# Expert routing in a Mamba2 and mixture-of-experts kernel: top-2 sums of the groups by pair sums on GpSimd and one maximum on VectorE

### Which function is being tuned?

```python
logits = x @ gate_w.T
scores = sigmoid(logits)
scores_for_choice = scores + gate_bias[None, :]
grp = scores_for_choice.reshape(T, NG, E // NG)                 # NG = 8, E = 64
group_scores = jnp.sum(jax.lax.top_k(grp, 2)[0], axis=-1)       # sum of the two largest of each group
_, gidx = jax.lax.top_k(group_scores, TOPK_GROUP)               # 4 groups stay
masked = jnp.where(emask > 0, scores_for_choice, 0.0)
_, topk_idx = jax.lax.top_k(masked, TOP_K)                      # 8 experts of a token
topk_w = scores[topk_idx] / (sum + 1e-20) * 2.5                 # weights, scattered into rw
routed = sum over experts of rw * (silu(x @ gw.T) * (x @ uw.T) @ dw.T)
```

### What does the change do?

VectorE's part up to the group scores (the bias add, ten maxima and minima, and a final sum: twelve instructions) goes. GpSimd, after its early low parts and before the low parts of the whole chunks, adds the bias and writes the 28 sums of two experts for each group and token tile, in seven instructions, one for each distance between the two. VectorE takes one maximum over the 28 sums. The routing pieces are placed anew. After the change VectorE does the products of half products 9 to 11 and of step 0 with no routing between them; then it takes one piece after the half product of each step from 1 on, and two in steps 3, 9 and 10, as far as any are left. Before, four pieces were taken after half product 9, two after 10, and two after each from step 0 on.

```diff
-PIECES = 2
+TWICE = (3, 9, 10)
...
-        t1h, t1l = cut(BT * NG, 4), cut(BT * NG, 4)
-        t2h, t2a, t2l, t2b = (cut(BT * NG, 2) for _ in range(4))
-        t3h, t3a, t3b, gs = (cut(BT * NG, 1) for _ in range(4))
+        pairs, gs = cut(BT * NG, EPG * (EPG - 1) // 2), cut(BT * NG, 1)
...
+        tree_link = sem("tree_link")
...
             rstd2(1)
             low_parts(LOWS[5])
 
+            def tree():
+
+                pt = pool.tensor_tensor
+                ch = choice.rearrange("p t (g e) -> p (t g) e", g=NG)
+                pool.wait_ge(rows_in, 16)
+                pool.wait_ge(scores_ready, 1)
+                pt(choice, scores, bc(rows[:, ROW_GB:ROW_GB + E], 1, BT), ALU.add).then_inc(tree_link, 1)
+                pool.wait_ge(tree_link, 1)
+                first = 0
+                for apart in range(1, EPG):
+                    n = EPG - apart
+                    ins = pt(pairs[:, :, first:first + n], ch[:, :, 0:n], ch[:, :, apart:EPG], ALU.add)
+                    first += n
+                ins.then_inc(tree_link, 1)
+
+            tree()
+
...
-                dve.wait_ge(scores_ready, 1)
-                step = routed(tt(choice[:, own, :], scores[:, own, :], bc(rows[:, ROW_GB:ROW_GB + E], 1, BT), ALU.add))
-                yield
-                dve.wait_ge(route_link, step)
-
-                tt(h1, ch[:, :, 0:4], ch[:, :, 4:8], ALU.max)
-                step = routed(tt(l1, ch[:, :, 0:4], ch[:, :, 4:8], ALU.min))
-                yield
-                dve.wait_ge(route_link, step)
-                tt(h2, h1[:, :, 0:2], h1[:, :, 2:4], ALU.max)
-                tt(m2, h1[:, :, 0:2], h1[:, :, 2:4], ALU.min)
-                step = routed(tt(k2, l1[:, :, 0:2], l1[:, :, 2:4], ALU.max))
...
-                step = routed(tt(g1, h3, k3, ALU.add))
+                g1 = gs.rearrange("p n o -> p (n o)")
+                g2 = g1.rearrange("p (t g) -> p t g", t=BT)
+
+                dve.wait_ge(tree_link, 2)
+                step = routed(dve.tensor_reduce(g1, pairs, X, ALU.max))
                 yield
                 dve.wait_ge(route_link, step)
...
-            half_hidden(9)
-            take(routing, 4)
-            half_hidden(10)
-            take(routing, 2)
-            half_hidden(11)
+            half_hiddens(9, SPLIT)
...
-                take(routing, PIECES)
+                take(routing, (e > 0) + (e in TWICE))
```

### Where does the old version spend its time?

One profiled execution on the slowest core, in us unless ns is written; L12 is line 12 of the kernel. 1 busy time (PEld: TensorE's weight loads), 2 busy tenths in 40 slices (PEclk: granted clock), 3 DMA queues, 4 the chain that ended last, 5 costly groups with the idle time before them and its releaser, 6 DMA issues.

```text
span 151.1 us, 2572 instructions; the slowest of 8 cores (147.0 to 151.1 us)
## 1 busy us (share of the span) xinstructions
PE 139.9 (93%) x717; PEld 114.7 (76%) x717; DVE 120.5 (80%) x278; ACT 97.6 (65%) x203; POOL 90.3 (60%) x128
## 2 busy tenths in 40 slices
PE   6749998999999798899999999999999999999991
PEld 4524785877989687788888888888888888888880
DVE  3570297775955849984899999999999999999962
ACT  0363977417736887446898686777877777767530
POOL 2468026354757660007665899977897778974250
PEclk9995999999999999999988889999999999999999
DMA  3584603030153343000410442513331200000002
GB/s 73 119 293 185 253 0 107 4 106 2 37 176 104 104 109 99 4 0 5 137 69 0 118 112 88 138 70 104 104 103 22 90 0 0 0 2 0 7 0 69
DMA packets 5726, 11.38 MB, mean 75 GB/s; under 512 B 1040, under 2 KB 2192, under 8 KB 5712
## 3 DMA queue, kind: packets, MB, share of 16 engines
q1 hardware_dynamic: 4976, 10.89, 24.1%
q10 hardware_dynamic: 736, 0.33, 0.9%
HBM read 10.95 MB, written 0.26 MB: 74 GB/s over the span
## 4 chain that ended last, share of the span: by engine, by line
PE 76%; DVE 10%; DMA 4%; ACT 4%; POOL 2%; ACTq 1%; issue 1%; DVEq 0%
PE bank L941 19%; PE bank L942 18%; PE bank L943 18%; PE bank L951 4%; DMA arena<-in_rows 4%; PE bank L952 3%; DVE arena L701 2%; PE bank L929 2%; PE bank L966 2%; PE bank L1012 1%; PE bank L978 1%; PE bank L1014 1%; ACT L524 1%; ACT L446 1%; PE bank L1013 1%
## 5 line engine op out<-in xcount | busy, mean ns | idle before, releaser
L358 POOL TENSOR_TENSOR w_lo<-w_stage,w_hi 128x384 fp32r<-128x384 f32 x46 | 46.2, 1014 | 36.3 <-ACT w_hi L431 36.3
L941 PE MATMUL bank<-x_hi,w_hi 128*128 128x512 f32 (+1 forms) x116 | 41.8, 360 | 1.4 <-DVE arena L701 1.4
L942 PE MATMUL bank<-x_hi,w_lo 128*128 128x512 f32 (+1 forms) x116 | 40.6, 350 | 0.0
L943 PE MATMUL bank<-x_lo,w_hi 128*128 128x512 f32 (+1 forms) x116 | 40.5, 349 | 0.0
L565 ACT ACTIVATE h_hi<-arena 128x512 fp32r<-128x512 f32 x46 | 28.9, 632 | 12.6 <-PE bank L943 12.5
L402 POOL TENSOR_TENSOR h_lo<-arena,h_hi 128x208 fp32r<-128x208 f32 x46 | 31.5, 696 | 7.6 <-ACT h_hi L565 7.5
L873 DVE TENSOR_TENSOR h_lo<-arena,h_hi 128x304 fp32r<-128x304 f32 x46 | 29.1, 656 | 0.3 <-ACT h_hi L565 0.3
L894 DVE TENSOR_TENSOR arena<-arena,bank 128x512 f32<-128x512 f32 x44 | 28.7, 675 | 0.0
L941 PEld LDWEIGHTS bank<-x_hi,w_hi 128*128 128x128 f32 x116 | 22.2, 192 | 5.2 <-DVE arena L701 2.0
L829 DVE TENSOR_TENSOR arena<-bank,arena 128x512 f32<-128x512 f32 x34 | 23.1, 680 | 2.4 <-PE bank L943 2.4
L560 ACT ACTIVATE arena<-bank 128x512 f32<-128x512 f32 x34 | 20.2, 594 | 6.5 <-PE bank L943 6.4
(11 more groups left out here) (154 smaller groups left out, 172.0 us busy)
## 6 DMA issues: line engine op xcount, KB each, us to landing
w_stage<-in_wall SPq DMA_DIRECT2D x23, 384.0 KB, 3.3
arena<-in_wc SPq DMA_DIRECT2D x3, 256.0 KB, 6.5
arena<-in_wc SPq DMA_DIRECT2D x1, 384.0 KB, 7.5
arena<-in_x SPq DMA_DIRECT2D x2, 64.0 KB, 2.4
arena<-in_x ACTq DMA_DIRECT2D x2, 64.0 KB, 2.8
arena<-in_wc SPq DMA_DIRECT2D x1, 128.0 KB, 5.5
arena<-in_mo SPq DMA_DIRECT2D x1, 128.0 KB, 7.4
out<-arena SPq DMA_DIRECT2D x1, 128.0 KB, 1.7
```

Of the source, the lines that this page charges most:

```text
L358: pool.tensor_tensor(w_lo[:, at], staged(i), w_hi[:, at].bitcast(F32), ALU.subtract).then_inc(wlo_ready, 1)
L941: pe.matmul(o, wk[0], hi, start=first, stop=False)
L942: pe.matmul(o, wk[1], hi, start=False, stop=False)
L943: return pe.matmul(o, wk[0], lo, start=False, stop=final)
```

### How long did it take before?

| what | value |
|---|---|
| time, median of 3 runs | 152.87 us (151.82 to 153.08) |
| profiled execution, its own time | 152.95 us |
| its span, slowest core | 151.1 us |
| span of the eight cores | 147.0 to 151.1 us |
| TensorE (PE) busy | 139.9 us, 93% |
| VectorE (DVE) busy | 120.5 us, 80% |
| ScalarE (ACT) busy | 97.6 us, 65% |
| GpSimd (POOL) busy | 90.3 us, 60% |
| PE in 60 to 70 us | 9.16 us of 10 |
| PE in each 10 us from 70 to 130 us | 10.00 us of 10 |
| granted PE clock in 80 to 90 us | 0.81 of full speed |
| chain that ended last | PE 76%, DVE 10%, DMA 4%, ACT 4% |

### Did it help?

The kernel now needs 0.69% less time.

| | before | after |
|---|---|---|
| time, median | 152.73 us (21 runs) | 151.66 us (21 runs) |
| ratio | | 0.9931, 95% interval 0.9907 to 0.9954 |
| profiled execution, its own time | 152.95 us | 150.71 us |
| its span, slowest core | 151.1 us | 148.5 us |
| spans of the cores | 147.0 to 151.1 us | 145.7 to 148.5 us |

What follows compares the result with a forecast made beforehand. TensorE, without gaps from 70 us on, bounds the kernel, so an earlier start moves the end equally. Of 1.4 us of waits some 0.4 remains: 152.87 - 1.0 = 151.9 us, range 150.6 to 153.3 us.

Steps and rivals of the forecast that it cites:

- TensorE's waits on VectorE: Between 56 and 68 us, TensorE's waits for VectorE to free banks: 1.4 us in three, of which some 0.4 remains.
- the long pieces ahead of products 19 and 20: Long routing pieces still standing before half products 19 and 20: the reason some 0.4 us of TensorE's waits remains.
- VectorE saves about 1.3 us: On VectorE, some 2.4 us of instructions removed and a maximum over 896 elements added, estimated at 1.1 us.
- GpSimd's time: Bias add and seven sums in GpSimd's idle time: 3.9 us, 55.9 to about 59.8; VectorE waits about 0.3 us.
- The slack behind the maximum: VectorE's maximum ends near 60.9 us, about 0.5 us ahead of the point where TensorE needs the next bank.
- The strongest way to the other side: GpSimd's strided sums take 6 us or more, VectorE frees banks 2 us later: about 154.0 us; no separate chance given.

### Why was the prediction right in the sum and wrong in the cause?

**The sum.** The forecast was 151.9 us, a gain of 1.0, from TensorE's waits on VectorE shrinking from 1.4 to 0.4 us. Measured were 151.66 us and a ratio of 0.9931 (0.9907 to 0.9954), a gain of 1.05. The stage from TensorE's last logits matmul to its transposes of the routing weights fell from 16.08 to 14.85 us, on all undisturbed cores alike. The total held, and so did its place; the terms did not, and that they gave the right total is luck. The listed waits fell from 1.4 to 0.5 us and 0.29 us of delay came in without being listed as a wait, which together is a gain of 0.6. The stage gained 1.23, because a stop costs more than its listed wait (0.59 listed, 0.86 lost by start times) and some late starts before were not listed either. And the 1.23 are a gain of 1.6 from the new places, for which the forecast had no term, less 0.37 us that the offload cost.

**The cause is the spacing of the routing pieces, not the work taken off VectorE.** The routing is cut into pieces that VectorE takes between its products. With only the pieces placed anew, one after most half products instead of two, and the old compare tree whole on VectorE, the kernel took 0.9886 of the time before (0.9827 to 0.9944) and the stage 14.49 us: 1.6 us gained, more than the change has. With the GpSimd sums and the maximum, but two pieces after each half product, it took 1.0134 of before (1.0088 to 1.0181) and the stage 16.95 us: 0.9 us lost. At the new places the offload costs 14.85 - 14.48 = 0.37 us of stage. With the offload and every piece where it had been before, the kernel took 156.74 us (one run) where the kernel before took 151.91: VectorE stood 5.26 us for GpSimd's sums.

**What spacing does.** A half product takes TensorE 0.72 us, and half product i may start only when VectorE has done the product of half product i - 4, which frees its bank. Where two routing pieces stood behind each product, VectorE's products 14 to 18 started at 60.63, 61.93, 63.49, 64.35 and 65.56 us: 4.93 us for four steps in which TensorE needs 2.88. After the change they started at 60.64, 61.25, 62.27, 62.93 and 63.78: 3.14 us. Four of the five in each timeline of VectorE, before (core 4) and after (core 5):

```profile
60.63 0.42 DVE L701 TENSOR_TENSOR arena<-bank,arena 128x256 f32<-128x256 f32 x1
...
61.93 0.41 DVE L701 TENSOR_TENSOR arena<-bank,arena 128x256 f32<-128x256 f32 x1
...
63.49 0.42 DVE L701 TENSOR_TENSOR arena<-bank,arena 128x256 f32<-128x256 f32 x1
...
65.56 0.75 DVE L701 TENSOR_TENSOR arena<-bank,arena 128x256 f32<-128x256 f32 x2
```

```profile
60.64 0.41 DVE L717 TENSOR_TENSOR arena<-bank,arena 128x256 f32<-128x256 f32 x1
...
61.25 0.41 DVE L717 TENSOR_TENSOR arena<-bank,arena 128x256 f32<-128x256 f32 x1
...
62.27 0.42 DVE L717 TENSOR_TENSOR arena<-bank,arena 128x256 f32<-128x256 f32 x1
...
63.78 0.41 DVE L717 TENSOR_TENSOR arena<-bank,arena 128x256 f32<-128x256 f32 x1
```

The pieces left out there went to later products, and TensorE has no listed wait on VectorE there. The prediction saw the long pieces ahead of products 19 and 20 as what would remain (0.29 us of it did, ahead of half product 23), but its sum had no term for the spacing.

**"VectorE saves about 1.3 us": this step failed.** The sizes were right: 1.1 us forecast for the maximum, 1.09 measured, and about 2.4 us of instructions removed. But nine of the twelve removed ones, 1.87 us, had stood in a gap in which VectorE waits for ScalarE to load two tables. With them gone VectorE idles 3.16 us instead of 1.36, and the product behind the gap starts 3.46 us after the logits instead of 3.53: 0.07 us gained from 1.87 us of work. Off that gap, the change took away three small instructions (some 0.6 us) and put in 1.09 us of maximum and 0.41 us of waiting. Where it counts, VectorE's chain grew by 0.9 us instead of shrinking by 1.3.

The Trainium skill, "ScalarE: Activation LUTs", section "What ACT_TABLE_LOAD costs", puts the load itself at about 1283 ns. The trace agrees, 1.28 us for each of the two. The section adds a drain of about 1380 ns to every switch; here the next activation began 0.01 us after the first load ended (55.22 to 55.23 us) and the load 0.02 us after the activation ahead of it, so for this case the measurement decides: a switch cost 1.3 us. By the page's drain, once for each of the two switches, the gap would be some 2.8 us longer, as an estimate.

**GpSimd's time.** Forecast: 3.9 us, ready at 59.8, a wait of 0.3. Measured: 3.43 us, from 56.18 on, ready at 59.61, a wait of 0.41. The elements of the sums were cheaper than the 2.1 ns that were reckoned: the smallest sum (32 elements) took 0.277 us and the largest (224) 0.565, which is 1.5 ns an element. The Trainium skill, "GPSIMD Engine Reference", section "Elementwise — side-by-side cycle accounting", has about 2.6 cycles an element for such an add, and its section "Specifications" has 1.2 GHz for the clock. The rows of before agree: (726 - 318) / 192 = 2.1 ns, which at that clock is 2.55 cycles. The change's own sums do not, with 1.5 ns or 1.8 cycles, and there the measurement decides; what makes them cheaper was not isolated.

**The slack behind the maximum.** The forecast had about 0.5 us from the end of the maximum to the point where TensorE needs the next bank. The maximum ended at 60.73 and half product 18 started at 61.42, but product 14 had to run in between and ended at 61.05, so 0.37 us were left. They are not usable: with GpSimd's sums done twice, 2.77 us later, the stage grew by 2.78 us. The changed kernel's half product 23 started 0.29 us late as it was, with no slack for a later product 19.

**The strongest way to the other side** was a slow GpSimd: sums of 6 us or more, banks free 2 us later, and a time of 154.0, 1.1 us above before. Its condition did not come true, as the sums took 2.71 us. Made to take 5.48 us by doing them twice, they had TensorE stand 2.31 us ahead of one half product, so the mechanism was sound. The price was too low: the stage was 1.55 us and the time 2.2 us above before (154.15 us against 151.91 on that chip, ratio 1.0169).

What stays open: with the offload and two pieces after each half product, and with the doubled sums, the slowest core lost more than the stage did (1.3% and 1.7% by the ratios, 1.0% and 1.5% by the medians, for 0.6% and 1.0% of stage). On some cores the clock fell as well (0.85 us of stage on two cores with the doubled sums); how much of the rest is the clock was not isolated.

### What carries over to other kernels?

Before crediting an offload with the time of what it takes away, look at what ends the idle time in front of the next needed instruction: work in a gap that another engine makes (here ScalarE's table loads) is worth nothing when it goes, and its replacement can land where there is no gap. Where a chain of side work is threaded through a pipeline with a few buffers, what counted here is the longest stretch of it between two buffer releases against the consumer's period (1.3 to 1.6 us against 0.72); spread it thinly first, as that alone gained more than the offload and the spreading together. Compare variants by a stage that runs on every core alike: the stage told 14.48 from 14.85 us, where the times of the slowest core (ratios with intervals of 0.9827 to 0.9944 and 0.9907 to 0.9954) could not.

### What did the runs show of the hardware?

After an idle stretch of TensorE its clock fell on none, some or all of the cores, mostly on more of them the longer the stretch was; that the stretch is the cause was not isolated. With GpSimd's sums done twice, each core's TensorE waited about 2.3 us ahead of one half product. On six cores the clock stayed at full. On two it fell. On one of these, 0.3 us after work began again, matmuls of 256 columns, until then 0.12 us apart, started 0.21 us apart for 3.4 us, and the stage took 18.47 instead of 17.63 us. Timeline of TensorE on that core (core 5):

```profile
61.22 0.38 PE L929 MATMUL bank<-x_hi,w_hi 128*128 128x256 f32 x1 [2.32 <-DVE arena L719]
61.45 0.28 PE L930 MATMUL bank<-x_hi,w_lo 128*128 128x256 f32 x1
61.56 0.37 PE L931 MATMUL bank<-x_lo,w_hi 128*128 128x256 f32 x1
61.73 0.42 PE L929 MATMUL bank<-x_hi,w_hi 128*128 128x256 f32 x1
61.95 0.41 PE L930 MATMUL bank<-x_hi,w_lo 128*128 128x256 f32 x1
```

About the same stretch by busy time, first on core 5 with a granted clock of 0.50 (the level of 1.2 GHz), then on core 1, whose clock stayed at 1.00 (2.4 GHz):

```profile
62.00:65.00 3.00, 3.00 (x16) 3.00 (x16) 3.00 (x24) 1.51 (x4) 0.00 (x0) 0.50 0.00 0
```

```profile
64.50:67.50 3.00, 3.00 (x26) 2.85 (x25) 2.99 (x23) 2.03 (x5) 0.00 (x0) 1.00 0.00 0
```

PE shows as fully busy in both, with 16 matmuls in one and 26 in the other: the busy share doesn't tell them apart, the count and the clock do. The Trainium skill, "TensorE: Matmul & The Clock Gate", section "Part 1: The HAM clock gate", has the same two levels, set by how busy the engine has been of late. The traces agree on the levels. On idle stretches, the wait of 0.5 us in the changed kernel left the clock at 1.00 on all eight cores from 54 to 69 us, the wait of 2.3 us was followed by a fall on two, and that of 3.3 to 4.8 us, with the offload at the old places, by a lower clock on all eight (0.50 to 0.74 from 59 to 64 us). But a long stretch is not all that stands ahead of a lower clock: before the change one core of eight (core 5) had matmuls 0.21 us apart from 52.8 to 56.0 us, after a wait of 0.96 us, and four had a clock of 0.81 from 80 to 90 us with TensorE busy for 10.00 us of 10. A wait put ahead of TensorE can thus come with a price of its own that varies from core to core, here 0.85 us on two cores of eight.
